# The second attention's context sums, turned round on TensorE: weights stationary, 192 features streaming

## The chip, the cores and the metric

The kernel runs on one NeuronCore of a Trainium2 chip. The metric is the device time of one execution in microseconds; three executions of the kernel before took 1021.9, 1022.61 and 1025.26 us, so the median is 1022.61 us. The trace that is read below is of a fourth execution, taken by the profiler.

## The reference, cut to what matters

A block of 256 tokens of 256 features passes through six sublayers, each added to the residual x: a cross attention over 4096 context rows of 192 features, a self attention, a quantised feed-forward, the second cross attention with a state-space convolution and a feed-forward inside it, a gated recurrence, and a mixture of 32 experts. The change lies in the second cross attention (`_L1_xattn_ref`), of which this is the part that matters:

```python
Q = (x_text @ Wq).reshape(Bb, Tt, H, DH)
K = (x_vision @ Wk).reshape(Bb, Gg, H, DH)
scores = jnp.einsum('bthd,bghd->bhtg', Q, K) / np.sqrt(DH)
scores = jnp.where(vision_mask[:, None, None, :], scores, -jnp.inf)
topv, topi = jax.lax.top_k(scores, K_TOP)
probs = jax.nn.softmax(topv, axis=-1)
attn = jnp.zeros_like(scores).at[bi, hi, ti, topi].set(probs)
attn_mean = attn.mean(axis=1)
V = x_vision @ Wv
c_t = jnp.einsum('btg,bgd->btd', attn_mean, V)
c_t = c_t * text_mask[..., None]
x = layernorm(x_text, g_norm_in, b_norm_in)
scale_in, shift_in = jnp.split(c_t @ W_film_in + b_film_in, 2, axis=-1)
x = x * (1.0 + mod_gate * scale_in) + mod_gate * shift_in
y = s4d(x, ...)
```

There are 256 tokens, 4096 context rows of 192 features and 4 heads; each head keeps its 32 highest scores per token, and `attn_mean` is the mean of the four sparse rows of weights.

## The kernel before, in words

Each engine has its own instruction stream, written out by hand, and the engines meet only at semaphores. An engine takes its stream strictly in order, so a step that waits holds up all that stands behind it.

**The second attention** works on half heads: n = 0 to 7 is one tile of 128 tokens (t = n // 4) of one head (h = n % 4). For each n:

- TensorE computes scores of 128 tokens against 4096 rows in 8 chunks of 512 (`masked_scores`, L816 in fp32, and L818, which adds the mask in bf16).
- ScalarE copies each chunk out of PSUM (`keep_scores`, L1068), through four banks.
- VectorE finds the 32 highest (`find`: 64 instructions of L1631, then L1635 to L1639). TensorE adds up a count of them (L828), and VectorE reads that count (`settle`, L1661) and goes on.
- ScalarE takes exponentials of all 4096 scores (L1077), VectorE zeroes what is not in the top (`weigh_top`, L1673), ScalarE scales by the reciprocal sum (L1090 or L1093), and GpSimd (L1258), for the last two n VectorE (L1688, L1693), adds the four heads of a token tile up in AM, 128 tokens by 4096 rows.

**The context sums.** Instead of V the kernel weighs the context itself: it needs zc = context' x AM' (192 features by 256 tokens), which is then multiplied by Wv (L839). AM stands by tokens and has to be turned first. `weigh_context(t)` does it for one token tile in 8 groups of 4 key tiles (a key tile is 128 context rows). Group g is 4 transposes (L792) into bank 4 or 5; ScalarE copies them to AMT, two buffers in the unused tile wqkv (`keep_turned`, L998); and `context_sum` (L805) adds the key tiles up in banks 6 and 7. TensorE's order is transposes 0 and 1, sums 0, transposes 2, sums 1, and so on, up to sums 6 and 7 in a row.

In the kernel before, `context_sum` has the context as the stationary operand. The 192 features don't fit in 128 columns, so each key tile takes two matmuls: one with 128 stationary columns into bank 6 and one with 64 into bank 7, each streaming 128 tokens of AMT. That is 64 matmuls for a token tile. Each fp32 matmul is two rows of the trace, each with its own weight load.

```python
for c, w in ((0, P), (1, C1)):
    last = nc.tensor.matmul(bank(6 + c)[0:w, t * P:(t + 1) * P], ctxn[:, kt, c * P:c * P + w],
                            AMT[:, g % 2, u, :], start=(kt == 0), stop=(kt == KT - 1))
```

**Where the two calls stand.** On TensorE `weigh_context(0)` stands after the count of n = 5 and ahead of `masked_scores(7)`, so the scores of the last half head and the count of n = 6 queue behind all of it. On ScalarE the eight copies of `keep_turned(0)` stand ahead of the scaling of n = 4 (L1090), the exponentials of n = 5 (L1077) and `keep_scores(7)`. `weigh_context(1)` comes after everything else of the attention; behind it ScalarE copies zc out of banks 6 and 7 (L1100, L1101), and TensorE applies Wv (L839), the modulations (L694) and the convolution (L731, L850). In the middle of `keep_turned(1)`, after group 4, ScalarE takes the square root of the layer norm "xin" (L278), with a table load.

**What waits for zc_ready.** TensorE ahead of L839, VectorE ahead of the modulation, and the sync engine's queue, which then issues the loads of W1, W2, the shared expert and all 32 experts.

Of the kernel before, what the change touches and what calls it, by code (L numbers as in the profile page):

```python
# [17 lines left out]
P = 128  # L18
T = 256
TT = T // P  # L20
D = 256
M = 4096
CD = 192
C1 = CD - P
KT = M // P
# [29 lines left out]
def perceiver_kernel(nc, A, out):  # L55
    ctx = ExitStack()
    with ctx:
        sems = {}

        def S(name):  # L60
            if name not in sems:
                sems[name] = ctx.enter_context(nc.semaphore(name))
            return sems[name]

        def sb(name, shape, dt=F32, scope=None):
            return (scope or ctx).enter_context(nc.sbuf_tensor(name, shape, dt))
# [18 lines left out]
        ident = sb("ident", [P, P])  # L85
# [60 lines left out]
        zc = sb("zc", [P, 2, T])  # L146
# [15 lines left out]
        bqkv = sb("bqkv", [P, 3 * D])  # L162
# [41 lines left out]
        ctxn = sb("ctxn", [P, KT, CD], F32, big)  # L204
# [14 lines left out]
        cand, cand_left = (v[:, :, :].rearrange("p t d -> p (t d)") for v in (y, zT))  # L219

        mask8, mask8b = bqkv[0:8, 0:512], cT[:, 0, :].bitcast(BF16)
        q1 = [w[:, k, :] for w in (wo, wout) for k in range(2)]

        AMT = wqkv[:, :, 0:4 * P].rearrange("p n (u t) -> p n u t", u=4)
# [23 lines left out]
        bank = lambda b: PS[:, b, :]  # L248
# [84 lines left out]
        def _(sp):  # L333
# [94 lines left out]
            def load(to, rows_, done):  # L428
                sp.dma_start(to, rows_).then_inc(S(done), 16)
# [83 lines left out]
            load(ctxn[:, :, :], A["ctx"].rearrange("(k p) c -> p k c", p=P), "ctxn_in")  # L513
            load(mask8, rows_scratch[0].rearrange("(c k) -> c k", c=8), "mask8_in")

            sp.wait_ge(S("zc_ready"), 2)
            load(w1[:, :, :], rows2(A["L1_xattn_W1"]), "w12_in")
            load(w2[:, :, :], rows2(A["L1_xattn_W2"]), "w12_in")
            load(sgu[:, :, :, :], A["sguT"].rearrange("p (k g i) -> p k g i", k=2, g=2), "shared_in")
# [10 lines left out]
        def _(pe):  # L530
# [21 lines left out]
            for m in range(2):  # L552
                for k in range(2):
                    last = nc.tensor.matmul(bank(5)[:, m * T:(m + 1) * T], wq[:, k, m * P:(m + 1) * P], zT[:, k, :],
                                            start=(k == 0), stop=(k == 1))
# [18 lines left out]
            for n in range(16):  # L574
# [4 lines left out]
                for d in range(LA):  # L579
                    last = nc.tensor.matmul(o[:, d, :], UV[:, s, d, 0:LA], UV[:, s, d, LA:2 * LA],  # L580
                                            start=True, stop=True)
# [98 lines left out]
            for t in range(TT):  # L680
                for k in range(2):
                    last = nc.tensor.matmul(bank(t)[:, 0:D], zT[:, k, t * P:(t + 1) * P], wo[:, k, :],
                                            start=(k == 0), stop=(k == 1))
# [26 lines left out]
            for t in range(TT):  # L710
                for c in range(2):
                    for k in range(2):
                        last = nc.tensor.matmul(bank(2 * t + c)[:, 0:384], zT[:, k, t * P:(t + 1) * P],
                                                wqkv[:, k, c * 384:(c + 1) * 384], start=(k == 0), stop=(k == 1))
# [4 lines left out]
            for c in range(CH):  # L719
                if c >= 2:  # L720
                    pe.wait_ge(S("k1_kept"), c - 1)
                for k in range(2):
                    last = nc.tensor.matmul(bank(4 + c % 2), wk1[:, k, :], ctxT2[:, k, c * 512:(c + 1) * 512],
                                            start=(k == 0), stop=(k == 1))
# [16 lines left out]
            for n in range(2):  # L741
                for k in range(2):
                    b = (4 + k if n == 0 else 6 + k)
                    for i, r in enumerate(FR):
                        last = nc.tensor.transpose(bank(b).bitcast(BF16)[:, i * P:i * P + r],
                                                   wint[0:r, n, i, k * P:(k + 1) * P], identb[0:r, 0:r])
                    last.then_inc(S("wT_full"), 1)
            for m in range(2):
                pe.wait_ge(S("wT_kept"), m + 1)
                for i, r in enumerate(FR):  # L750
                    last = nc.tensor.transpose(bank(4 + m).bitcast(BF16)[0:r, i * P:(i + 1) * P],
                                               wdint[:, m, i * P:i * P + r], identb[:, :])
# [9 lines left out]
            for i, r in enumerate(FR):  # L762
                for n in range(2):
                    for k in range(2):
                        last = nc.tensor.matmul(bank(i)[0:r, n * T:(n + 1) * T], guT[:, n, k, i * P:i * P + r],
                                                xqT[:, k, :], start=(k == 0), stop=(k == 1))
                last.then_inc(S("gu_full"), 1)
            pe.wait_ge(S("hq_ready"), 1)
            for m in range(2):
                for i, r in enumerate(FR):  # L770
                    last = nc.tensor.matmul(bank(6)[:, m * T:(m + 1) * T], wdT[0:r, i, m * P:(m + 1) * P],
                                            hq[0:r, i, :], start=(i == 0), stop=(i == 5))
# [6 lines left out]
            for k in range(2):  # L779
                last = nc.tensor.matmul(bank(5)[:, 0:T], wq1[:, k, :], zT[:, k, :], start=(k == 0), stop=(k == 1))  # L780
# [18 lines left out]
            def context_sum(t, g):  # L799
                pe.wait_ge(S("AMT_kept"), 8 * t + g + 1)  # L800
                pe.wait_ge(S("ctxn_in"), 16)
                for u in range(4):
                    kt = 4 * g + u
                    for c, w in ((0, P), (1, C1)):
                        last = nc.tensor.matmul(bank(6 + c)[0:w, t * P:(t + 1) * P], ctxn[:, kt, c * P:c * P + w],  # L805
                                                AMT[:, g % 2, u, :], start=(kt == 0), stop=(kt == KT - 1))
                last.then_inc(S("zc_full"), 1)

            def masked_scores(n):
# [15 lines left out]
            for n in range(8):  # L825
# [3 lines left out]
                                 start=True, stop=True).then_inc(S("count_full"), 1)  # L829
# [3 lines left out]
                    masked_scores(n + 2)  # L833
            weigh_context(1)
            pe.wait_ge(S("zc_ready"), 2)
            pe.wait_ge(S("film_in"), 16 * 18)
            for m in range(2):
                for k in range(2):
                    last = nc.tensor.matmul(bank(0)[:, m * T:(m + 1) * T], wv1[:, k, m * P:(m + 1) * P], zc[:, k, :],  # L839
                                            start=(k == 0), stop=(k == 1))  # L840
# [7 lines left out]
            for t in range(TT):  # L848
                for f in range(4):
                    last = nc.tensor.matmul(bank(5)[:, t * D:(t + 1) * D], dftT[:, f, t * P:(t + 1) * P], Yf[:, f, :],  # L850
                                            start=(f == 0), stop=(f == 3))
# [3 lines left out]
            for m in range(8):  # L855
                for k in range(2):
                    last = nc.tensor.matmul(bank(m // 2)[:, m % 2 * T:(m % 2 + 1) * T], w1[:, k, m * P:(m + 1) * P],  # L857
                                            zT[:, k, :], start=(k == 0), stop=(k == 1))
                if m % 2 == 1:
                    last.then_inc(S("h1_full"), 1)  # L860
            for m in range(8):
                if m % 2 == 0:
                    pe.wait_ge(S("Gh_ready"), m // 2 + 1)
                for t in range(TT):
                    last = nc.tensor.matmul(bank(4 + t)[:, 0:D], Gh[:, m, t * P:(t + 1) * P], w2[:, m, :],
                                            start=(m == 0), stop=(m == 7))
# [5 lines left out]
            for n, w in enumerate((wgg, wgc)):  # L872
                for m in range(2):
                    for k in range(2):
                        last = nc.tensor.matmul(bank(n)[:, m * T:(m + 1) * T], w[:, k, m * P:(m + 1) * P], zT[:, k, :],
                                                start=(k == 0), stop=(k == 1))
# [6 lines left out]
            for t in range(TT):  # L883
                for k in range(2):
                    last = nc.tensor.matmul(bank(7)[:, t * E:(t + 1) * E], zT[:, k, t * P:(t + 1) * P], router[:, k, :],
                                            start=(k == 0), stop=(k == 1))
# [32 lines left out]
            for n in range(E + 4):  # L919
                if n == 2:  # L920

                    pe.wait_ge(S("wtok"), 1)
                    for t in range(TT):
                        last = nc.tensor.transpose(bank(7)[0:2 * E, t * P:(t + 1) * P],
                                                   wtok[:, t, :], ident[:, :])
# [7 lines left out]
        def _(act):  # L933
# [5 lines left out]
            for i in range(4):  # L939
                for u in range(4):  # L940
                    c, m = 2 * i + u // 2, u % 2
# [67 lines left out]
            def copy(to, frm, waits, done):  # L1009
                for name, v in waits:  # L1010
                    act.wait_ge(S(name), v)
                nc.scalar.copy(to, frm).then_inc(S(done), 1)  # L1012
# [34 lines left out]
            for m in range(2):  # L1047
                last = nc.scalar.activation(zT[:, m, :], bank(6)[:, m * T:(m + 1) * T], ACT.Copy,
                                            scale=small[:, 56 + m:57 + m])
# [7 lines left out]
            for h in range(4):  # L1057
                hs = slice(32 * h, 32 * h + 32)
                last = nc.scalar.copy(q1[h][hs, :], bank(5)[hs, 0:T])
# [14 lines left out]
            for n in range(8):  # L1074
                t, h = divmod(n, 4)
# [21 lines left out]
                if g == 4:  # L1097
                    ln_sqrt(act, "xin")
            act.wait_ge(S("zc_full"), 16)
            nc.scalar.copy(zc[:, 0, :], bank(6)[:, 0:T]).then_inc(S("zc_ready"), 1)  # L1100
            nc.scalar.copy(zc[0:C1, 1, :], bank(7)[0:C1, 0:T]).then_inc(S("zc_ready"), 1)  # L1101
            copy(cT[:, :, :], bank(0), [("feature_proj", 2)], "feature_kept")
            ln_sqrt(act, "ln4")
            keep_features(act, zT, 6, "ln4")
            for m in range(8):
                act.wait_ge(S("h1_full"), m // 2 + 1)
                last = nc.scalar.activation(Gh[:, m, :], bank(m // 2)[:, m % 2 * T:(m % 2 + 1) * T], ACT.Gelu,
                                            bias=b1[:, m:m + 1])
# [7 lines left out]
            for n, (to, f) in enumerate(((gt, ACT.Sigmoid), (cd, ACT.Tanh))):  # L1116
                act.wait_ge(S("gru_full"), n + 1)
                for m in range(2):
                    last = nc.scalar.activation(to[:, m, :], bank(n)[:, m * T:(m + 1) * T], f, bias=bgc[:, n, m:m + 1])
# [167 lines left out]
        def _(dve):  # L1287
# [10 lines left out]
            for b in (6, 7):  # L1298
                last = nc.vector.memset(bank(b)[:, 0:T], 0.0)
# [209 lines left out]
            for t in range(TT):  # L1509
                for c in range(2):  # L1510
                    last = tt(qkv[:, t, c * 384:(c + 1) * 384], bank(2 * t + c)[:, 0:384], bqkv[:, c * 384:(c + 1) * 384], ALU.add)
# [33 lines left out]
            for w, a in rows_of:  # L1545
                last = ts(w, w, small[:, 16 + a:17 + a], QMAX, ALU.mult, ALU.min)
# [165 lines left out]
            def modulate(v, fm):  # L1712
                link(tt(v, fm[:, :, 0:D], v, ALU.mult))
                link(tt(v, v, fm[:, :, D:2 * D], ALU.add))

            dve.wait_ge(S("zc_ready"), 2)
            modulate(z[:, :, :], modulation(0, 1, bfi[:, :], "film_in_full"))
            nc.vector.sem_inc(S("conv_ready"), 1)
            link(tt(y[:, :, :], z[:, :, :], both(dskip[:, :]), ALU.mult))
# [19 lines left out]
            for t in range(TT):  # L1739
                last = tt(xt[:, t, :], xt[:, t, :], bank(4 + t)[:, 0:D], ALU.add)  # L1740
# [8 lines left out]
            for m in range(2):  # L1749
                last = nc.vector.tensor_tensor_scan(cT[:, m, :], gt[:, m, :], cd[:, m, :], 0.0, ALU.mult, ALU.add)  # L1750
# [19 lines left out]
            for t in range(TT):  # L1770
                last = ts(wtok[:, t, 0:E], rt[:, 2, t, :], small[:, 88 + t:89 + t], 2.5, ALU.mult, ALU.mult)
# [100 lines left out]
```

## Time and profile before

| | |
|---|---|
| three executions | 1021.9, 1022.61, 1025.26 us |
| the profiled execution | 1019.34 us |
| its span, first to last instruction | 1017.6 us |
| TensorE busy | 684.5 us (67%) |
| VectorE busy | 664.0 us (65%) |
| ScalarE busy | 444.0 us (44%) |
| GpSimd busy | 243.4 us (24%) |
| context sums (L805), matmul rows | 256 rows, 70.3 us busy |
| mean granted TensorE clock | 0.80 of full speed |

The span is 1.7 us shorter than the profiled execution's own time. The busy share of an engine is an average over stages with different limits, so the rows that count are those of the two stretches in which the context sums run, from 717 to 782 us and from 813 to 847 us. The granted clock has two levels, 1.2 GHz (0.50 in the tables) and 2.4 GHz (1.00). Matmul rows overlap, since each lasts from its start to the end of its pipeline: the pace is the distance between starts, not the mean duration. "issue" as a releaser means that the engine waited for nothing that the profile shows.

### The profile page before, as it was taken

The numbers are of one execution on the slowest core, as the hardware profiler recorded it, in microseconds if no ns is written. First come the engines' busy times: TensorE is split into PE (matmuls) and PEld (weight loads), VectorE is DVE, ScalarE is ACT, GpSimd is POOL, SyncE is SP. The second block draws the span as 40 slices with busy tenths as digits, with TensorE's granted clock in tenths as the row PEclk, the third lists the DMA queues.
The fourth block names the chain that finished last, engine by engine and source line by source line (L and its number), as shares of the span: only waits on it lengthen the run. The fifth ranks groups of instructions, "written<-read, shape, count | busy, mean of one in ns | idle before, by whom it ended". The sixth has DMA issues, their size and how long they took to land.

```text
span 1017.6 us, 12278 instructions
## 1 busy us (share of the span) xinstructions
PE 684.5 (67%) x4113; PEld 439.6 (43%) x4118; DVE 664.0 (65%) x1417; ACT 444.0 (44%) x744; POOL 243.4 (24%) x183
## 2 busy tenths in 40 slices
PE   6866301389999998983721475745797097747998
PEld 2455201245555555542311232212463064536997
DVE  4899857777777677632785339999904933235776
ACT  2377437426555555560130244466116120225664
POOL 2147435300000000001533000045001200005997
PEclk9977755579999999995865578887657589777999
DMA  8000690133556543437102100000000006800000
GB/s 199 1 22 4 83 108 10 20 46 40 62 63 74 66 56 45 128 89 249 37 0 69 55 1 0 1 0 0 1 0 1 0 1 278 362 0 1 1 2 12
DMA packets 33867, 55.70 MB, mean 55 GB/s; under 512 B 13416, under 2 KB 28520, under 8 KB 31600
## 3 DMA queue, kind: packets, MB, share of 16 engines
q1 hardware_dynamic: 33808, 54.94, 25.5%
q8 instruction: 33, 0.54, 0.2%
q14 instruction: 26, 0.21, 0.1%
HBM read 38.90 MB, written 1.31 MB: 40 GB/s over the span
## 4 chain that ended last, share of the span: by engine, by line
DVE 25%; PE 17%; issue 4%; POOL 3%; ACT 3%; DVEq 0%; ACTq 0%; POOLq 0%
PE PS L805 7%; DVE y L1631 6%; DVE EB L1673 3%; POOL prod L1241 3%; DVE m L1635 2%; PE PS L816 2%; DVE h_part L1779 2%; DVE euc L1795 2%; DVE zT L1637 2%; ACT h_part L1012 1%; DVE hw L1796 1%; PE PS L792 1%; DVE euc L1794 1%; PE PS L694 1%; PE PS L857 1%
## 5 line engine op out<-in xcount | busy, mean ns | idle before, releaser
L1423 DVE TENSOR_REDUCE mxp<-PS 128x1 f32<-128x1024 f32 x128 | 150.9, 1220 | 64.8 <-PE PS L591 64.8
L1006 ACT ACTIVATE prob<-PS 128x512 f32<-128x512 f32 x256 | 139.1, 595 | 97.9 <-PE PS L599 94.3
L599 PE MATMUL PS<-qst,kst 128*128 128x256 f32 x512 | 98.8, 305 | 15.1 <-DMA qst<-rows 11.0
L599 PEld LDWEIGHTS PS<-qst,kst 128*128 128x128 f32 x512 | 76.0, 190 | 53.0 <-ACT prob L1006 29.0
L591 PE MATMUL PS<-kst,qst 128*128 128x512 f32 x256 | 93.7, 453 | 1.5 <-DVE mxp L1423 1.5
L580 PE MATMUL PS<-UV 128*16 128x16 f32 x512 | 16.3, 186 | 97.7 <-POOL UV L1212 60.5
L1258 POOL TENSOR_TENSOR AM<-AM,EB 128x4096 f32<-128x4096 f32 x4 | 35.5, 8863 | 182.9 <-ACT EB L1093 182.9
L1631 DVE MAX8 y<-Asc 128x8 f32<-128x64 f32 x512 | 65.6, 206 | 15.1 <-ACT Asc L1068 14.9
L805 PE MATMUL PS<-wqkv,ctxn 128*128 128x128 f32 (+1 forms) x256 | 70.3, 400 | 4.5 <-ACT wqkv L998 4.5
L616 PE MATMUL PS<-prob,vst 128*17 128x256 f32 x1024 | 68.6, 386 | 0.9 <-ACT prob L1006 0.9
L1228 POOL MEMSET wraw<- 64x512 f32 x1 | 0.5, 519 | 272.8 <-DVE zT L1488 272.8
L897 PE MATMUL PS<-z_part,gu_part 128*128 128x256 f32 x432 | 61.7, 295 | 5.8 <-POOL gu_part L1268 5.6
L897 PEld LDWEIGHTS PS<-z_part,gu_part 128*128 128x128 f32 x432 | 55.9, 197 | 7.1 <-issue 6.3
L580 PEld LDWEIGHTS PS<-UV 128*16 128x16 f32 x512 | 14.7, 101 | 101.4 <-POOL UV L1212 64.0
L591 PEld LDWEIGHTS PS<-kst,qst 128*128 128x128 f32 x256 | 42.4, 204 | 33.2 <-issue 17.4
L1673 DVE SCALAR_TENSOR_TENSOR EB<-Asc,m,EB 128x4096 f32<-128x4096 f32 x8 | 35.9, 4485 | 30.5 <-ACT EB L1077 30.2
L805 PEld LDWEIGHTS PS<-wqkv,ctxn 128*128 128x128 f32 (+1 forms) x256 | 42.9, 219 | 29.7 <-issue 21.5
L816 PE MATMUL PS<-k1T,wout 128*128 128x512 f32 x64 | 43.4, 768 | 14.1 <-ACT Asc L1068 13.6
L1068 ACT ACTIVATE Asc<-PS 128x512 f32<-128x512 f32 x64 | 36.6, 595 | 35.2 <-PE PS L818 27.4
L816 PE MATMUL PS<-k1T,wo 128*128 128x512 f32 x64 | 38.1, 680 | 18.4 <-ACT Asc L1068 16.6
L1268 POOL TENSOR_TENSOR gu_part<-gup,gu_part 128x512 fp32r<-128x512 f32 x32 | 46.9, 1466 | 3.4 <-ACT gu_part L1012 3.2
L285 PE MATMUL PS<-ident,z 128*128 128x128 f32 x32 | 8.4, 413 | 57.2 <-DVEq L1570 19.8
(337 smaller groups left out, 1343.2 us busy)
## 6 DMA issues: line engine op xcount, KB each, us to landing
kst<-k_hi SPq DMA_DIRECT2D x32, 256.0 KB, 6.5
gup<-in_gupT_dram SPq DMA_DIRECT2D x4, 2048.0 KB, 23.9
kst<-k_lo SPq DMA_DIRECT2D x16, 256.0 KB, 8.6
down<-in_downT_dram SPq DMA_DIRECT2D x4, 1024.0 KB, 25.9
ctxn<-in_ctx_dram SPq DMA_DIRECT2D x1, 3072.0 KB, 11.1
ctxT<-in_ctxT_dram SPq DMA_DIRECT2D x4, 512.0 KB, 5.7
opart<-ostage SPq DMA_DIRECT2D x128, 16.0 KB, 2.1
ctxT<-in_ctxT_dram SPq DMA_DIRECT2D x1, 2048.0 KB, 13.2
```

Source lines behind the costliest of these rows:

```text
L591: last = nc.tensor.matmul(bank(2 * (s % 2) + u), qst[:, h % 4, t * P:(t + 1) * P], kst[:, h // 2 % STACKS, c * 1024 + u * 512:c * 1024 + ( ...
L599: last = nc.tensor.matmul(bank(4 + j % 2)[:, u * T:(u + 1) * T], kst[:, h // 2 % STACKS, (2 * j + u) * P:(2 * j + u + 1) * P], qst[:, h % ...
L616: last = nc.tensor.matmul(bank(6 + par)[b:b + HD + 1, 0:T], vst[:, kt, p * 2 + par, :], prob[:, j % BUFS, u * T:(u + 1) * T], start=(kt < ...
L805: last = nc.tensor.matmul(bank(6 + c)[0:w, t * P:(t + 1) * P], ctxn[:, kt, c * P:c * P + w], AMT[:, g % 2, u, :], start=(kt == 0), stop=(k ...
L816: nc.tensor.matmul(bank(c % 4), q1[h][:, t * P:(t + 1) * P], k1T[:, c * 512:(c + 1) * 512], start=True, stop=False)
L897: last = nc.tensor.matmul(bank(n % 3)[:, g * T:(g + 1) * T], gu_part[:, n % 3, wp, k, g * I:(g + 1) * I], z_part[:, zp, k, :], start=(k + ...
L1006: nc.scalar.activation(prob[:, i % BUFS, :], bank(4 + i % 2), ACT.Exp, scale=HD ** -0.5)\
L1068: nc.scalar.activation(Asc[:, n % 3, c * 512:(c + 1) * 512], bank(c % 4), ACT.Copy, scale=32 ** -0.5)\
L1268: nc.gpsimd.tensor_tensor(parts[:, 1], gu_of(n), parts[:, 0].bitcast(F32), ALU.subtract)\
L1423: nc.vector.reduce_max(mxp[:, n, s:s + 1], PS[:, 2 * (s % 2):2 * (s % 2) + 2, :].rearrange("p a b -> p (a b)"), AX).then_inc(S("s_free"), 1)
L1631: last = nc.vector.max(cand[:, 8 * c:8 * c + 8], a[:, PART * c:PART * (c + 1)])
L1673: link(stt(EB[:, s, :], Asc[:, n % 3, :], m8[:, s, TOP - 1:TOP], EB[:, s, :], ALU.is_ge, ALU.mult, accum_out=small[:, 68 + s:69 + s]))
```

## The change

`context_sum` swaps its operands: the turned weights AMT (128 keys by 128 tokens) are stationary and 192 features of the context stream past. A key tile is one matmul instead of two, into bank 6 for t = 0 and bank 7 for t = 1, and the sums stand by tokens (128 tokens by 192 features). Since L839 needs them by features, both are copied to a new view zct (in the tile bqkv, which is not in use then), turned by four transposes into banks 4 and 5, and copied to zc. The count of zc_ready goes from 2 to 4, and who waited for 2 on the sync engine's queue, TensorE and VectorE waits for 4.

```diff
+        zct = bqkv[:, 0:TT * CD].rearrange("p (t c) -> p t c", t=TT)
...
-            sp.wait_ge(S("zc_ready"), 2)
+            sp.wait_ge(S("zc_ready"), 4)
...
                 for u in range(4):
                     kt = 4 * g + u
-                    for c, w in ((0, P), (1, C1)):
-                        last = nc.tensor.matmul(bank(6 + c)[0:w, t * P:(t + 1) * P], ctxn[:, kt, c * P:c * P + w],
-                                                AMT[:, g % 2, u, :], start=(kt == 0), stop=(kt == KT - 1))
+                    last = nc.tensor.matmul(bank(6 + t)[:, 0:CD], AMT[:, g % 2, u, :], ctxn[:, kt, :],
+                                            start=(kt == 0), stop=(kt == KT - 1))
                 last.then_inc(S("zc_full"), 1)
...
             weigh_context(1)
             pe.wait_ge(S("zc_ready"), 2)
+            for c, w in ((0, P), (1, C1)):
+                for t in range(TT):
+                    last = nc.tensor.transpose(bank(4 + c)[0:w, t * P:(t + 1) * P], zct[:, t, c * P:c * P + w], ident[:, :])
+                last.then_inc(S("zc_full"), 1)
+            pe.wait_ge(S("zc_ready"), 4)
...
             act.wait_ge(S("zc_full"), 16)
-            nc.scalar.copy(zc[:, 0, :], bank(6)[:, 0:T]).then_inc(S("zc_ready"), 1)
-            nc.scalar.copy(zc[0:C1, 1, :], bank(7)[0:C1, 0:T]).then_inc(S("zc_ready"), 1)
+            for t in range(TT):
+                nc.scalar.copy(zct[:, t, :], bank(6 + t)[:, 0:CD]).then_inc(S("zc_ready"), 1)
+            act.wait_ge(S("zc_full"), 17)
+            nc.scalar.copy(zc[:, 0, :], bank(4)[:, 0:T]).then_inc(S("zc_ready"), 1)
+            act.wait_ge(S("zc_full"), 18)
+            nc.scalar.copy(zc[0:C1, 1, :], bank(5)[0:C1, 0:T]).then_inc(S("zc_ready"), 1)
...
-            dve.wait_ge(S("zc_ready"), 2)
+            dve.wait_ge(S("zc_ready"), 4)
```

On TensorE the first token tile stands between the count of n = 5 (L828) and the scores of n = 7 (L816). PS<-wqkv,ctxn is a sum whose second-named operand, the context, is stationary; the last two numbers are output rows and streamed columns. Before, up to the third group of transposes:

```order
L828 MATMUL PS<-small 1x1
L792 MATMUL PS<-ident,AM 128x128 x8
L805 MATMUL PS<-wqkv,ctxn 128x128
L805 MATMUL PS<-wqkv,ctxn 64x128
L805 MATMUL PS<-wqkv,ctxn 128x128
L805 MATMUL PS<-wqkv,ctxn 64x128
...
L792 MATMUL PS<-ident,AM 128x128 x4
```

And of the change, the same place on TensorE, where transposes are L793:

```order
L828 MATMUL PS<-small 1x1
L793 MATMUL PS<-ident,AM 128x128 x8
L805 MATMUL PS<-ctxn,wqkv 128x192 x4
L793 MATMUL PS<-ident,AM 128x128 x4
L805 MATMUL PS<-ctxn,wqkv 128x192 x4
```

The eight alternating sums of a group have become four of one shape, and the order of groups and transposes has stayed.

ScalarE's stream at the second token tile, from the copies of turned weights (AMT lies in wqkv) to the copy behind Wv, before:

```order
L998 COPY wqkv<-PS 128x512 x5
L278 ACT_TABLE_LOAD
L278 ACTIVATE sd<-mv,eps 128x2
L998 COPY wqkv<-PS 128x512 x3
L1100 COPY zc<-PS 128x256
L1101 COPY zc<-PS 64x256
L1012 COPY cT<-PS 128x512
```

And of the change, the same place on ScalarE (zct lies in bqkv):

```order
L1003 COPY wqkv<-PS 128x512 x5
L279 ACT_TABLE_LOAD
L279 ACTIVATE sd<-mv,eps 128x2
L1003 COPY wqkv<-PS 128x512 x3
L1106 COPY bqkv<-PS 128x192 x2
L1108 COPY zc<-PS 128x256
L1110 COPY zc<-PS 64x256
L1017 COPY cT<-PS 128x512
```

Two copies of 192 features have come in. TensorE's stream of the change behind the second token tile, with the four new transposes (L838) ahead of Wv (L844, which was L839):

```order
L793 MATMUL PS<-ident,AM 128x128 x4
L805 MATMUL PS<-ctxn,wqkv 128x192 x8
L838 MATMUL PS<-ident,bqkv 128x128 x2
L838 MATMUL PS<-ident,bqkv 64x128 x2
L844 MATMUL PS<-zc,wv 128x256 x4
```

Before, L839 stood straight behind the last sum. Nothing else has moved on any engine.

## Rows read from the trace of the kernel before

**Rows 1.** The chain that ended last, 722 to 783 us; start us, us, what
```profile
722.74 5.46 PE PS L805 x16
728.19 1.05 PE PS L792 x4
729.24 5.09 PE PS L805 x16
...
759.90 10.47 PE PS L805 x32
770.38 2.01 PE PS L816 x2
...
781.48 0.13 PE PS L828 x2
...
782.75 8.12 DVE y L1631 x64
```

**Rows 2.** The same chain, 813 to 847 us
```profile
813.46 1.97 PE PS L792 x8
...
825.15 0.59 PE PS L792 x4
825.74 2.93 PE PS L805 x16
...
845.90 0.37 ACT zc L1100
846.27 0.27 ACT zc L1101
```

**Rows 3.** Timeline of the weight loads (PEld), 728 to 731 us; in brackets the idle time before
```profile
728.82 0.55 PEld L805 LDWEIGHTS PS<-wqkv,ctxn 128*128 128x128 f32 x2
729.59 0.29 PEld L805 LDWEIGHTS PS<-wqkv,ctxn 128*64 128x64 f32 x2 [0.22 <-issue]
730.21 0.50 PEld L805 LDWEIGHTS PS<-wqkv,ctxn 128*128 128x128 f32 x2 [0.33 <-issue]
```

**Rows 4.** The chain, fp32 matmuls of one shape at the high clock: 512 and 256 columns
```profile
777.18 0.86 PE PS L816 x2
...
888.27 6.92 PE PS L865 x32
```

**Rows 5.** Timeline, weight loads of the router: 128 columns each, 32 columns streaming
```profile
918.21 1.78 PEld L885 LDWEIGHTS PS<-router,zT 128*128 128x128 f32 x8 [1.08 <-ACT zT L291]
```

**Rows 6.** Timeline, transposes at the high and at the low clock
```profile
717.11 1.09 PE L792 MATMUL PS<-ident,AM 128*128 128x128 f32 x8
...
876.28 1.12 PE L285 MATMUL PS<-ident,z 128*128 128x128 f32 x4 [6.85 <-DVE z L272]
```

**Rows 7.** Stretches: us, PE, PEld, DVE, ACT, POOL busy (x), granted clock, DMA share, GB/s
```profile
722.70:770.40 47.70, 47.66 (x153) 29.93 (x153) 16.62 (x78) 11.19 (x9) 0.00 (x0) 0.50 0.00 1
813.40:822.80 9.40, 9.34 (x33) 6.35 (x33) 7.11 (x16) 1.76 (x3) 0.00 (x0) 0.50 0.00 0
822.80:845.90 23.10, 23.06 (x128) 15.09 (x128) 2.29 (x5) 4.51 (x8) 0.00 (x0) 1.00 0.00 1
593.90:597.50 3.60, 3.34 (x4) 1.48 (x6) 0.00 (x0) 0.60 (x1) 0.00 (x0) 0.50 0.00 0
...
878.00:884.20 6.20, 6.13 (x14) 4.83 (x15) 0.00 (x0) 2.14 (x4) 0.00 (x0) 0.50 1.02 431
```

**Rows 8.** Timeline of VectorE, 737 to 782 us
```profile
737.53 0.08 DVE L1639 DVE_READ_ACCUMULATOR zT<-y,m,small 128x1 f32 x1
767.84 4.49 DVE L1673 SCALAR_TENSOR_TENSOR EB<-Asc,m,EB 128x4096 f32<-128x4096 f32 x1 [30.22 <-ACT EB L1077]
...
772.68 0.21 DVE L1677 TENSOR_SCALAR small<-small,tmask 128x1 f32<-128x1 f32 x1
781.74 0.17 DVE L1661 COPY small<-PS 1x1 f32<-1x1 f32 x1 [8.85 <-PE PS L828]
```

**Rows 9.** Timeline, ScalarE's copy of a score chunk
```profile
779.37 0.60 ACT L1068 ACTIVATE Asc<-PS 128x512 f32<-128x512 f32 x1 [0.48 <-PE PS L818]
```

**Rows 10.** Groups by form, 722.7 to 770.4 us: count | busy us, mean ns | idle before
```profile
L805 PEld LDWEIGHTS PS<-wqkv,ctxn 128*128 128x128 f32 x64 | 16.4, 317 | 13.0 <-issue 8.2 <-ACT wqkv L998 4.8
```

## The prediction

> **What bounds the kernel now.** I read the busy shares first: TensorE 67%, VectorE 65%, neither a bound for the whole span. So I went to the chain of waits around the changed lines. In [rows 1] the reader is to see that the chain runs on TensorE without a break from the first context sum at 722.74 us to the count at 781.48 + 0.13 us, and only then goes to VectorE's search at 782.75. The context sums of the first token tile and the scores of n = 7 behind them are the path. In [rows 2] the chain is on TensorE again from 813.46 to 845.90 us, then on ScalarE's two copies. The same work has two prices: four key tiles (16 rows of L805) take 5.09 us in [rows 1] and 2.93 us in [rows 2]. [Rows 7] say why: the granted clock was 0.50, the lower level of 1.2 GHz, over all 47.7 us of the first tile, and in the second it rose to 1.00 (2.4 GHz) 9.4 us after the transposes began.
>
> Then I asked what TensorE does in those 5.09 us. A pass is one of the two rows of an fp32 matmul. 256 streamed columns of one shape take 6.92 / 32 = 0.216 us a pass at the high clock, 512 take 0.43 [rows 4]; so 128 take 0.108, at the low clock 0.213. A key tile has four passes, 0.85 us low, but takes 1.29: the 47.64 us from 722.74 to 770.38, less six groups of transposes of 1.05, over 32 key tiles [rows 1]. The rest is in [rows 3]: the loads that follow transposes (128 stationary columns after 128) come with no idle time ahead of them, but each change from 128 stationary columns to 64, or back, has 0.22 or 0.33 us of idle loader in front, and the first load of the new shape is not hidden. The router's eight loads of 128 columns, under streams of 32, take 1.78 us, 0.22 each [rows 5]: with one shape throughout, the load alone costs no more than a pass of 128 columns.
>
> **The change part by part.** *Context sums.* The change has one shape, 128 stationary, 192 streaming. A pass is 192 columns: 1.5 x 0.108 = 0.162 us high, 0.32 low, longer than a hidden load (0.22 low). A key tile is two passes, a group of four key tiles 8: 2.56 us low, 1.30 high, where four now take 5.09 and 2.93. *Transposes.* These also stop following a 64-column load: bounds are 1.05 us low as now [rows 1] and half of 8 in 1.09 us, so 0.54 high [rows 6]; pace alone gives 4 x 0.213 = 0.85 low. I take 0.85 low and 0.43 high. ScalarE's copy between transposes and sums (0.6 us) has a group of sums and one of transposes to hide under, 3.4 us low and 1.7 high.
>
> *The clock.* Dense work found the clock low and had it high after 3.6 us (L816) and after 6.2 us (L857) [rows 7]. I take 5 us from the first sum, the middle; the bounds are 3 us, just under the shortest seen, and never, as in the first tile now.
>
> *First tile.* Eight groups of sums and six of transposes are 8 x 2.56 + 6 x 0.85 = 25.6 us low. With 5 us low and the rest high: 5 + 20.6 / 2 = 15.3 us, against 47.6 now. TensorE is through at 738.0 instead of 770.4. But that is not all gain, as something else is late next. ScalarE's exponentials of n = 5 stand behind its copies: they end 767.84 - 759.90 = 7.9 us after the last transposes [rows 1, 8]. In the change the last transposes end at 722.7 + 5 + (6 x 3.41 - 5) / 2 = 735.5, so the exponentials at 743.4. VectorE, idle from its search's end at 737.6 for 30.2 us now [rows 8], is idle for 6, and its weighing (5.05 us from 767.84 to 772.89) ends at 748.5. Meanwhile TensorE has made four chunks of scores of n = 7 and stands, all four banks full, until ScalarE has copied the first, 0.6 us [rows 9], at 744.0. The other four chunks at 0.86 + 0.22 us [rows 4] end at 748.3, and from the end of scores to the next search now takes 782.75 - 781.48 = 1.3 us [rows 1]. The search starts at 749.7 instead of 782.75: **33.0 us**. ScalarE's scaling and GpSimd's addition of n = 5 start behind the same chunks as now, and shift along.
>
> *Second tile.* The two first groups of transposes take 1.8 us as now. Then the same 25.6 us low, the clock high after 5: 1.8 + 15.3 = 17.1 us, against 845.90 - 813.46 = 32.4: **15.3 us**. ScalarE's square root with table load in the middle takes under a group's time and is hidden.
>
> *The tail.* Now two copies, 845.87 to 846.58 with the waits, 0.7 us [rows 2]. In the change two copies of 192 columns (at most the same 0.64), then four transposes, from 0.59 us [rows 2] to 1.12 [rows 6], the second pair beside the first copy, then the two copies again, and three handovers of 0.04: 1.9 to 2.4 us. It adds 1.2 to 1.7, I take **1.4**. All of it is on the path. The loads of W1, W2 and the experts queue behind zc_ready on the sync engine's queue and start later after the last sum by the same 1.4 us; so does all that reads them, so their distances stay. VectorE's layer norm of "xin" is ready before in both kernels.
>
> Sum: 33.0 + 15.3 - 1.4 = 46.9 us. The profiled execution's own 1019.34 us (span 1017.6 + 1.7) becomes 972.4. It lay 3.3 us under the median of the runs shown; with that the forecast is **975 us** in terms of the median.
>
> Two rules of the Trainium skill speak against this size. "TensorE: Matmul & The Clock Gate", section "Part 2: What happens when you issue a matmul", says that the next tile's weights load while this tile's matmul runs. By that rule the present sums would cost their streams alone, 0.85 us low a key tile, and the swap would be worth 32 x (0.85 - 0.64) = 7 us in the first tile instead of 22 at one clock; this trace disagrees for alternating shapes (1.29 us) and agrees for one shape [rows 4, 5]. The other is with the rivals.
>
> **The rivals.**
> - *The clock stays low through both tiles.* For it: it did so for 47.7 us in the first tile, with TensorE never idle [rows 7]. Against it: the second tile rose with the sparser form, and so did L816 and L857. Price: sums end at 748.3, scores of n = 7 behind them take the 11.1 us of [rows 1], search at 760.7: 22.0; second tile 27.4 us: 5.0; tail -1.7. That is 25.3 gained, 997 by the median; if one tile alone stays low, about 986. The Trainium skill, same page, section "Part 4: PE-mode transpose", says that the high clock doesn't engage for transposes; by that rule this rival gains weight, while here the clock rose in the second tile with transposes among the sums.
> - *The idle time is not of the change of shape, but of each matmul with short streams.* A key tile then keeps between half and all of its 1.29 - 0.85 = 0.44 us of idle time: 0.86 to 1.08 low. At half, the first tile takes 8 x 3.44 + 6 x 1.05 = 33.8 us for 47.6, with the scores behind it as now: 14 gained. The second gains in proportion, some 8, the tail costs 1.4: 21 gained, 1002 by the median, and at the whole 0.44 about 1013. Against it: [rows 3], the loads behind transposes.
> - *Slower: the turned weights can't be loaded beside a stream of 192 columns.* Each pass would be 0.32 stream, 0.32 load [rows 10] and the 0.33 idle of [rows 3] in series: 0.97, a key tile 1.94 for 1.29 now. The first tile costs 32 x 0.65 = 21 us more; the second, with the clock kept low, 8 x 7.76 + 6.3 + 1.8 = 70 for 32.4; with the tail some 60 slower, 1083. It decides from 0.65 us a pass on. Against it: [rows 4], where loads of 128 columns vanish under streams of 256.
> - *Nothing gained:* another wait holds the search at 782 us. Nothing in the rows waits there but ScalarE and TensorE, both freed.
>
> **How the numbers follow.** The forecast has 0.72; one tile alone low 0.12; both low 0.06; idle stays 0.05; slower 0.02; nothing 0.03. The forecast's own range is 966 (clock up after 3 us in both, no 3.3 us between profile and median) to 984 (clock falls back at the pause at 742 us and later stages meet it lower). With one tile low, to 990: that holds about 0.8. A measurement tells 0.3%, 3 us, from no change: faster 0.96, same 0.02, slower 0.02.
>
> **What would show it.** Right: in the profile after, L805 as 128 rows, weight loads with no idle time between them, groups of four key tiles at 2.6 us low and 1.3 high; the clock at 1.00 within 6 us of the first sum; VectorE's wait for the exponentials down from 30.2 to about 6 us; the search of n = 7 at about 750 us; from last sum to Wv 2.1 us. Wrong: idle loaders between equal shapes, a clock of 0.50 through either tile, or a new wait ahead of the search.

## The result, and the profile after

| | before | after |
|---|---|---|
| executions, median | 1022.94 us (1021.9 to 1025.26, 4 runs) | 971.87 us (970.98 to 977.2, 4 runs) |
| the profiled execution | 1019.34 us | 971.58 us |
| its span | 1017.6 us | 969.8 us |
| TensorE busy | 684.5 us | 635.1 us |
| matmul rows of L805 | 256 | 128 |

The ratio is 0.951, with a 95% interval of 0.947 to 0.955: 51 us less by the medians, 47.8 us less between the two spans. Where a ratio stands with an interval, here and below, executions more than 1.5% longer than the shortest of the same kernel are left out of it; medians and ranges hold all executions.

The chain that ended last, of the kernel after, 722 to 750 us, answers to [rows 1]; start us, us, what:

```profile
722.39 2.93 PE PS L805 x8
725.32 0.85 PE PS L793 x4
726.18 1.87 PE PS L805 x8
728.04 0.44 PE PS L793 x4
728.48 1.30 PE PS L805 x8
...
735.00 0.45 PE PS L793 x4
...
735.96 3.71 ACT AM L1095
739.67 3.60 ACT EB L1082
743.26 0.50 ACT Asc L1073
...
743.80 1.12 PE PS L816 x2
...
748.37 0.13 PE PS L828 x2
...
749.64 8.12 DVE y L1640 x64
```

Four key tiles are 8 passes and take 1.30 us at the high clock, where 16 passes took 2.93 [rows 2]. A pass is 0.163 us. The chain is no longer on TensorE from end to end: from the end of the last transposes at 735.45 us it goes over ScalarE's scaling and exponentials, back to TensorE for the last four chunks of scores, and reaches VectorE's search at 749.64 us. VectorE's waits in this stretch, and TensorE's weight loads, are the other half of the reading. Waits of the kernel after, 722 to 750 us (engine and line, what for, us in total, times, longest):

```profile
DVE EB L1682 <- ACT EB L1082: 6.1, 1, 6.1
ACT wqkv L1003 <- DVE small L1686: 5.2, 1, 5.2
...
PE PS L805 <- ACT wqkv L1003: 4.5, 1, 4.5
```

The 30.2 us of [rows 8] have become 6.1. The other two rows are not in the prediction. ScalarE's first copy of turned weights waits 5.2 us for VectorE's reciprocal, and behind it TensorE waits 4.5 us ahead of its first sum. The kernel before has the same pause; the last experiments come back to it. The timeline of the weight loads, kernel after, 727 to 731 us, for [rows 3]:

```profile
728.21 1.28 PEld L805 LDWEIGHTS PS<-ctxn,wqkv 128*128 128x128 f32 x8
729.46 0.52 PEld L793 LDWEIGHTS PS<-ident,AM 128*128 128x128 f32 x4
```

No load has idle time in front, so eight loads merge into one row. The granted clock, kernel after, in stretches of the two tiles (columns as in [rows 7]):

```profile
722.40:727.20 4.80, 4.80 (x16) 4.71 (x17) 4.27 (x35) 1.02 (x2) 0.00 (x0) 0.50 0.01 2
727.20:737.80 10.60, 10.60 (x73) 10.49 (x73) 9.79 (x44) 4.67 (x6) 0.00 (x0) 1.00 0.01 2
780.30:785.20 4.90, 4.85 (x18) 4.54 (x19) 4.90 (x8) 1.17 (x2) 0.00 (x0) 0.50 0.00 0
785.20:796.90 11.70, 11.70 (x80) 11.34 (x78) 4.49 (x13) 4.98 (x8) 0.00 (x0) 1.00 0.01 1
```

It rose 4.8 us after the first sum in the first tile, and 2.9 us after it (782.32) in the second. In the two further traces of this same kernel it rose after 5.5 and 4.4 us in the first tile, and after 3.3 and 2.7 in the second. The chain of the kernel after in the second tile, for [rows 2]:

```profile
780.35 1.97 PE PS L793 x8
782.32 2.75 PE PS L805 x8
...
794.34 2.62 PE PS L805 x16
796.98 0.55 ACT bqkv L1106 x2
...
797.57 0.45 PE PS L838 x2
798.05 0.37 ACT zc L1108
798.42 0.27 ACT zc L1110
...
798.74 2.01 PE PS L844 x8
```

The 47.8 us between the spans are made up as follows, each a difference of starts in the two chains:

- Ahead of the first sum: 0.35 us (722.74 to 722.39).
- First sum to search of n = 7: 60.01 before, 27.25 after: 32.8 us.
- That search to the transposes of the second tile: 30.71 in both.
- Second tile, first transposes to last sum: 32.4 before (813.46 to 845.87), 16.6 after (780.35 to 796.96): 15.8 us.
- Last sum to Wv: 0.71 before, 1.78 after: -1.07 us.
- From Wv to the end: 171.0 before, 171.1 after.

### The profile page after: what moved, and what is told of

The parts are those of the page before. It is cut to its first block, busy times and chain, and to the rows that moved or that the text cites. A ratio compares the mean times of both kernels' runs of the same rounds, so it can differ in the third digit from the quotient of the medians.

```text
span 969.8 us, 12037 instructions
## 1 busy us (share of the span) xinstructions
PE 635.1 (65%) x3994; PEld 419.0 (43%) x3994; DVE 663.5 (68%) x1417; ACT 443.7 (46%) x746; POOL 241.2 (25%) x183
## 4 chain that ended last, share of the span: by engine, by line
DVE 27%; PE 12%; ACT 4%; issue 4%; POOL 3%; DVEq 0%; ACTq 0%; POOLq 0%
DVE y L1640 6%; DVE EB L1682 3%; POOL prod L1250 3%; PE PS L805 2%; DVE m L1644 2%; DVE h_part L1788 2%; DVE euc L1804 2%; DVE zT L1646 2%; ACT h_part L1017 1%; DVE hw L1805 1%; PE PS L816 1%; DVE euc L1803 1%; PE PS L695 1%; PE PS L862 1%; PE PS L902 1%
## 5 line engine op out<-in xcount | busy, mean ns | idle before, releaser
L600 PE MATMUL PS<-qst,kst 128*128 128x256 f32 x512 | 99.5, 307 | 15.5 <-DMA qst<-rows 11.7
L1640 DVE MAX8 y<-Asc 128x8 f32<-128x64 f32 x512 | 65.6, 211 | 15.5 <-ACT Asc L1073 15.2
L816 PE MATMUL PS<-k1T,wout 128*128 128x512 f32 x64 | 40.6, 721 | 16.6 <-ACT Asc L1073 16.6
L816 PE MATMUL PS<-k1T,wo 128*128 128x512 f32 x64 | 38.7, 690 | 18.2 <-ACT Asc L1073 16.6
L1277 POOL TENSOR_TENSOR gu_part<-gup,gu_part 128x512 fp32r<-128x512 f32 x32 | 46.9, 1466 | 3.4 <-ACT gu_part L1017 3.2
L540 PE MATMUL PS<-ctxT,wk 128*128 128x512 f32 x64 | 31.6, 657 | 14.0 <-DMA ctxT<-in_ctxT_dram 9.9
L1082 ACT ACTIVATE EB<-Asc,small 128x4096 f32<-128x4096 f32 x8 | 29.6, 3698 | 19.9 <-DVE small L1676 19.9
```

The source lines that it names most:

```text
L600: last = nc.tensor.matmul(bank(4 + j % 2)[:, u * T:(u + 1) * T], kst[:, h // 2 % STACKS, (2 * j + u) * P:(2 * j + u + 1) * P], qst[:, h % ...
L816: nc.tensor.matmul(bank(c % 4), q1[h][:, t * P:(t + 1) * P], k1T[:, c * 512:(c + 1) * 512], start=True, stop=False)
L1277: nc.gpsimd.tensor_tensor(parts[:, 1], gu_of(n), parts[:, 0].bitcast(F32), ALU.subtract)\
L1640: last = nc.vector.max(cand[:, 8 * c:8 * c + 8], a[:, PART * c:PART * (c + 1)])
```

## The experiments

The theory was that each change of the number of stationary columns costs, and that the swap gains mostly because it leaves one shape. The rivals were that the change of output bank, or a short stream in itself, costs it. The first four kernels ran on one chip, on which the kernel before took 1021.64 us by the median of seven executions. Six of them lie between 1018.33 and 1028.46 us and one at 1001.75. What an edit is said to bring is the distance to that median; to the shortest execution it is 20 us less.

**One shape, operands not swapped.** The kernel before, with 64 features computed twice:

```diff
+                if t == 0 and g == 0:
+                    pe.wait_ge(S("top_found"), 6)
...
-                    for c, w in ((0, P), (1, C1)):
-                        last = nc.tensor.matmul(bank(6 + c)[0:w, t * P:(t + 1) * P], ctxn[:, kt, c * P:c * P + w],
+                    for c, f in ((0, 0), (1, C1)):
+                        last = nc.tensor.matmul(bank(6 + c)[:, t * P:(t + 1) * P], ctxn[:, kt, f:f + P],
...
-            nc.scalar.copy(zc[0:C1, 1, :], bank(7)[0:C1, 0:T]).then_inc(S("zc_ready"), 1)
+            nc.scalar.copy(zc[0:C1, 1, :], bank(7)[C1:P, 0:T]).then_inc(S("zc_ready"), 1)
```

The count of L828 moves to column 256 of bank 7, and VectorE reads it there. The new wait lets that reading come ahead of the first sum.

> The kernel before, but the second matmul of a key tile takes context features 64 to 191 (128 stationary columns, 64 of them computed twice) instead of 128 to 191. Still two matmuls a key tile, streams of 128 columns, banks 6 and 7 in turn. The one new wait (for the count of n = 5 to be read) costs about 0.6 us in the first tile. Theory of the prediction (the change of stationary shape costs the idle loader): passes of 0.213 us low and 0.108 high without idle, a group of four key tiles 3.4 low and 1.7 high for 5.1 and 2.9; with the clock up within 6 us in both tiles the first tile's 47.6 us become about 19, the second's 32.4 about 21, and the span is about 976 us. Rival (the change of output bank, or a short stream in itself, costs it): groups stay at 5.1 and 2.9 us and the span at 1017 to 1018 us. If the shape is right but the clock stays low, about 1000 us.

Measured: 978.28 us by the median (977.35 to 980.24, 4 runs), span 975.6. The chain of this kernel in the first tile, its weight loads there, and the first group of its second tile:

```profile
721.11 3.75 PE PS L807 x16
724.86 0.65 PE PS L792 x4
725.51 1.79 PE PS L807 x16
727.29 0.44 PE PS L792 x4
```

```profile
727.46 1.86 PEld L807 LDWEIGHTS PS<-wqkv,ctxn 128*128 128x128 f32 x16
```

```profile
783.51 3.42 PE PS L807 x16
```

The same number of matmuls and loads, with more columns loaded and the banks still in turn, takes 1.79 us a group instead of 2.93 at the same clock, 0.112 us a pass, and its loads have merged into rows of 16. Both rivals fall. A change of shape costs (2.93 - 1.79) / 7 = 0.16 us at the high clock, seven changes lying inside a group. At the low clock a group is 3.42 us instead of 5.09, so some (5.09 - 3.42) / 7 = 0.24; this is an estimate, as the 3.42 us are of the first group of a tile, and their last 0.2 us ran at the high clock. The transposes behind a group no longer follow 64 columns and give a second reading of one change: 0.59 - 0.44 = 0.15 us high, 1.05 - 0.85 = 0.20 low. What in the engine costs this time, no run shows.

**Fewer changes of shape.** The kernel before, with the two loops of a group exchanged:

```diff
-                for u in range(4):
-                    kt = 4 * g + u
-                    for c, w in ((0, P), (1, C1)):
+                for c, w in ((0, P), (1, C1)):
+                    for u in range(4):
+                        kt = 4 * g + u
```

> The kernel before, but within a group of four key tiles first the four matmuls with 128 stationary columns, then the four with 64: same matmuls, two changes of shape a group instead of eight. Theory: 16 passes of 0.213 us low and one change inside of about 0.2: 3.6 us low, 1.8 high, transposes 1.05 and 0.59 as before; with the clock up within 6 us the span is about 978 us; with the clock low through the first tile about 993 us. Rival (each matmul with a short stream pays): 5.1 and 2.9 us a group, 1018 us.

Measured: 982.17 us by the median (977.48 to 983.31, 4 runs), span 979.8. The chain of this kernel:

```profile
727.21 1.91 PE PS L805 x16
729.12 0.59 PE PS L792 x4
729.71 1.91 PE PS L805 x16
```

One change inside a group instead of seven: 1.91 us, 0.12 over the 1.79 of one shape, and the transposes behind 64 columns keep their 0.59. An exchange of two loops alone brings 39 us on a chip on which the swap brings 49. Not all of it is the idle loader. The first tile, from its first sum to the scores, takes 21.3 us here (722.43 to 743.72) for 47.6. Eight groups at 1.0 us less each would be 8 us at the high clock, and by an estimate from this kernel's first group (3.98 us for 5.46) 12 at the low one. The rest is the clock: it rose 4.5 us after the first sum here, and never in this tile of the kernel before.

**Streams shorter than a load.** The changed kernel, with each key tile in two streams of 96 features. Not shown: the same wait and moved count as in the first experiment, and ScalarE's two copies, which gather the halves from both banks:

```diff
-                    last = nc.tensor.matmul(bank(6 + t)[:, 0:CD], AMT[:, g % 2, u, :], ctxn[:, kt, :],
-                                            start=(kt == 0), stop=(kt == KT - 1))
+                    for c in range(2):
+                        last = nc.tensor.matmul(bank(6 + c)[:, t * P:t * P + 96], AMT[:, g % 2, u, :],
+                                                ctxn[:, kt, c * 96:(c + 1) * 96], start=(kt == 0), stop=(kt == KT - 1))
```

> The changed kernel, but each key tile's 192 features stream as two matmuls of 96, into banks 6 and 7, each with its own load of the same 128 stationary columns. One shape throughout; streams shorter than a load. Theory: a load of 128 columns (0.21 to 0.22 us low) is the bound of a pass, not the stream of 96 columns (0.16 low, 0.08 high): a group of four key tiles 3.4 us low and 1.7 high, for 2.6 and 1.3 of the changed kernel; span about 977 us. Rival a (the stream alone decides): groups as in the changed kernel, span 970 to 971 us. Rival b (short streams pay an idle part each, whatever the shape): 5 us a group low, above 1010 us.

Measured: 981.75 us by the median (980.28 to 983.54, 4 runs), span 979.0. The chain of this kernel, second tile:

```profile
784.08 3.55 PE PS L808 x16
787.63 0.85 PE PS L793 x4
...
791.71 1.76 PE PS L808 x16
793.48 0.44 PE PS L793 x4
```

The same 192 columns a key tile cost 1.76 us a group and not 1.30: 0.110 us a pass, and 0.22 low. The router's passes take 0.22 low under streams of 32 [rows 5], so the stream does not set this time; what both have in common is the load of 128 fp32 columns. Rival a falls, and so does rival b, which wanted 5 us a group low. In the changed kernel the stream of 192 columns (0.163 us) covers that load with 0.05 us to spare; that it is above the load is part of what the swap gains.

**The changed kernel again.**

> The changed kernel as it is, for comparison on the same chip: span 969 to 971 us, ratio to the kernel before 0.951.

Measured: 972.71 us by the median (972.2 to 975.68, 4 runs), span 970.3. Its median is 0.952 of the kernel before's 1021.64 on that chip, and 0.971 of the kernel before's shortest execution there, 1001.75.

**The wait that the profile after showed.** ScalarE's eight copies of the first tile stand behind two waits for VectorE's reciprocal that they don't need; here they go ahead of them. The same edit in the changed kernel and in the kernel before:

```diff
+                if n == 4:
+                    for g in range(8):
+                        keep_turned(act, 0, g)
                 act.wait_ge(S("r_ready"), n + 1)
                 act.wait_ge(S("r_ready"), n + 1)
                 if h == 0:
-                    if t == 1:
-                        for g in range(8):
-                            keep_turned(act, 0, g)
```

In the changed kernel:

> The changed kernel, but ScalarE's eight copies of turned weights of the first tile stand ahead of its two waits for VectorE's reciprocal of n = 4, which they don't need. The first copy then starts when the first transposes are done, at about 717.3 us instead of 721.8, and the first sum at about 718 instead of 722.4. If that wait holds the tile, the search of n = 7 starts 4 to 6 us earlier (745.5 us if TensorE's clock falls at 720 us as now, 743.3 if it stays high, since VectorE's own work, 737.2 + 5.1 + 1.0, is then the bound), and the span is 963.5 to 966 us. Rival: TensorE's start doesn't matter because something else holds the search; then the span stays at 970 us.

Measured: 969.74 us by the median (967.58 to 971.0, 6 runs), span 968.1; beside it the changed kernel took 972.40 us (970.25 to 977.4, 6 runs):

> The changed kernel as it is, beside the two others on the same chip: span about 970 us, 972 us by the median.

On this chip the kernel before took 1023.01 us by the median of eleven executions, from 1006.37 to 1024.67. Against it the ratio was 0.957 (0.950 to 0.964) with the move and 0.960 (0.952 to 0.968) without it. The chain of the kernel with the move, and the clock over its first tile:

```profile
724.79 8.12 DVE y L1639 x64
...
739.02 4.50 DVE EB L1681 x2
...
745.11 8.12 DVE y L1639 x64
```

```profile
719.80:732.90 13.10, 13.09 (x88) 12.96 (x89) 11.83 (x70) 5.72 (x8) 0.00 (x0) 1.00 0.01 3
```

The chain no longer leaves VectorE, and the clock stays high over the whole tile. From the start of one search to the start of the next are 20.3 us; in the trace of the changed kernel on the same chip they are 26.3. So some 6 us are there, the upper end of the 4 to 6 expected. The span, 968.1 us, is still over the 963.5 to 966 forecast, and only 2.7 us are left between the medians. The two sets overlap at 970.25 to 971.0, so a gain is likely and not settled. The two traces differ by 3.5 us: the search of n = 6 began 2.7 us later with the move (724.71 for 722.06), and the search before it as well (704.03 for 701.38), which lies ahead of the moved copies, so the delay is not their work. From Wv to the end they took 174.1 us with the move and 174.2 without, where the kernel after had taken 171.1. That stretch varies without the move too. The 16 rows of L855, for one, took 5.14 us in the kernel after and this long with the move:

```profile
811.70 6.71 PE PS L855 x16
```

In the changed kernel on the same chip they took as long:

```profile
815.18 6.77 PE PS L855 x16
```

In the kernel before:

> The same move of ScalarE's copies in the kernel before. If the first tile's sums are the path there from their first to their last, the whole 4.5 us of the earlier start come back: span about 1013 us. Should TensorE's clock not fall in the first tile because it has no pause ahead of it, more: 8 groups at 2.9 and 6 at 0.6 us are 27 us instead of 47.6, and the span is about 993 us. Rival: span stays at 1018 us.

Measured: 991.92 us by the median (990.77 to 994.36, 4 runs), span 991.8. That is 31 us under the kernel before's 1023.01; the ratio, which leaves out most of those eleven, is 0.979 (0.968 to 0.989). The longest of the four is 12 us under the shortest of those eleven. The chain of this kernel, and the clock over its first tile and at the start of its second:

```profile
719.28 3.19 PE PS L805 x16
722.48 0.59 PE PS L792 x4
723.06 2.93 PE PS L805 x16
...
740.65 6.05 PE PS L805 x32
```

```profile
719.20:746.70 27.50, 27.42 (x153) 18.06 (x153) 17.71 (x82) 9.46 (x10) 0.00 (x0) 1.00 0.00 1
787.50:796.80 9.30, 9.30 (x33) 6.30 (x33) 7.03 (x15) 1.76 (x3) 0.00 (x0) 0.50 0.00 0
```

For comparison the kernel before: TensorE's idle time ahead of its first sums, in brackets, and the clock in it:

```profile
722.74 5.46 PE L805 MATMUL PS<-wqkv,ctxn 128*128 128x128 f32 x16 [4.53 <-ACT wqkv L998]
```

```profile
718.20:720.30 2.10, 0.00 (x1) 0.00 (x0) 2.10 (x1) 0.00 (x0) 0.00 (x0) 1.00 0.00 0
720.40:722.70 2.30, 0.00 (x0) 0.00 (x0) 1.60 (x5) 0.60 (x2) 0.00 (x0) 0.50 0.00 0
```

This is the second of the two values expected. The instructions are those of [rows 1] to the last column, but without the pause the clock was high when they began and stayed there: 27.4 us instead of 47.6. In the kernel before the clock fell from 1.00 to 0.50 at 720.4 us, inside the pause and ahead of the first sum. All seven traces with a pause there have the first sum at 0.50, and the two without it at 1.00.

So the swap and the clock can be told apart. From its first sum to the scores, TensorE's first tile took 47.6 us before and 15.5 after (722.39 to 737.88). With the copies early, and the clock high in both, it took 27.4 and 13.1: at one clock shape and stream bring 14 us of the 32, and up to 20 could be had by the clock alone (the two overlap, as the changed tile with its pause still lost 2.4 us to its low start). The medians of the whole kernel say the same: with the copies early the swap is worth 22 us (991.92 to 969.74), and with them late 51.

## Why the prediction was right or wrong

- *Pace of the sums* (forecast 1.30 us a group high, 2.56 low): 1.30 high. Low, only the first group of each tile ran wholly at that clock, 2.93 and 2.75 us, 0.37 and 0.19 over the forecast. In the kernel before the first group of the first tile is longer than the later ones by the same 0.37 (5.46 for 5.09), so 2.56 may hold for the pace; the sum left the longer start out.
- *Its cause, the change of shape*: shown. One shape without the swap gives 1.79 us a group for 2.93, and fewer changes give 1.91. The rival that each short stream pays is refuted by both, and the change of bank by the first, in which the banks stay in turn.
- *The load hidden under 192 columns*: right, and shown from the other side: under 96 columns the load is the bound at 0.110 us a pass. The rival by which the load can't run beside the stream falls.
- *Transposes* (0.85 low, 0.43 high): 0.85 and 0.44.
- *The clock* (up 5 us after the first sum in both tiles, bounds 3 us and never): 4.8 and 2.9 us, the second just outside the bound. One thing was argued that the runs show differently. The prediction took the low clock of the first tile as a property of that tile, with a chance that it stayed. The experiment on ScalarE's waits shows the same matmuls at the high clock over the whole tile: the pause of 4.5 us ahead of them counted. The swap left that pause, and the tile began low as forecast, but nothing in the argument names that pause. What keeps the alternating form low once it has begun low, and lets it rise in the second tile after 9.4 us, no run here settles.
- *What is late next*: right in its order and nearly in its numbers. Exponentials done at 743.27 (743.4), first chunk copied at 743.76 (744.0), count at 748.37 (748.3), search at 749.64 (749.7). First tile 32.8 us for a forecast of 33.0.
- *Second tile*: 15.8 us for 15.3, in part by misses that cancel. The clock rose 2.1 us sooner than taken, which saves 1 us. Against it stand the longer first group (0.19) and the first transposes: the prediction took 1.8 us "as now", while both kernels take 1.97 [rows 2].
- *The tail*: +1.07 us for +1.4, and outside the stated 1.2 to 1.7. The sum counted all four transposes before the last copies, though the sentence beside it has the second pair run beside the first copy. The chain shows 0.45 us for the first two, and the other two are hidden; the copies of 192 columns took 0.55 for at most 0.64.
- *The sum*: 47.5 us for 46.9 in these terms, and a span of 969.8 for 970.7.
- *From the profiled execution to the median*: here the forecast was off. It added 3.3 us to 972.4, since the profiled execution of the kernel before lay that much under its median. That distance did not carry over: after the change the profiled execution (971.58) and the median (971.87) agree. Most of the 3 us between the forecast and the measured median is this term. The kernel before varied more, with executions from 1001.75 to 1028.46 us over three sets, the changed kernel from 970.25 to 977.4. The shortest, 1001.75 us, had the highest mean granted clock of its seven, 0.822 beside 0.79 to 0.81. On the other chip the two shortest, 1006.37 and 1007.52, again had the highest of their eleven, 0.813 and 0.809. A first tile that runs high in some executions would fit it, as that is worth 20 us; no trace of such an execution was taken. If so, the pause does not keep the clock low every time.

The rule of the Trainium skill that the next tile's weights load during this tile's matmul ("TensorE: Matmul & The Clock Gate", "Part 2: What happens when you issue a matmul") agrees with the streams of one shape here, at 0.112 us a pass of 128 columns, and not with the alternating one, at 2.93 / 16 = 0.183. The kernel before was on the side where it doesn't hold.

The sentence of the Trainium skill that the high clock doesn't engage for transposes ("TensorE: Matmul & The Clock Gate", "Part 4: PE-mode transpose") did not decide this case. By the trace of the kernel after, the clock rose 4.8 and 2.9 us after the first sum with four transposes between the groups of sums, and four transposes then took 0.44 us instead of 0.85. Whether transposes alone would raise it, no run here shows.

## What to carry to other kernels

When fp32 matmuls with short streams run slower than their columns, look at the weight loads: idle time in front of those whose number of stationary columns differs from the one before, and none in front of the others, means that the order of shapes is the cost, and exchanging two loops (39 us here) may bring most of what a rewrite brings (49 us). Part of both numbers is the clock, so look at the granted clock of the stretch before the gain is put down to the loads. Choose the operand that streams so that one pass lasts longer than the load of the next. And read the engine's pause ahead of a long stretch: what a waiting neighbour costs is not only the pause, but can be the clock of all that follows.

## What the runs showed that was not expected

- Behind a pause of 4.5 us the first tile of the kernel before took 47.6 us; the same 152 rows took 27.4 us without it. Moving eight copies on ScalarE, with nothing changed on TensorE, took 31 us off the median.
- Of the 51 us of the swap, 22 are left when that pause is gone from both kernels.
- A pass that loads 128 fp32 columns costs 0.110 us at the high clock and 0.22 at the low one, so this time follows TensorE's clock.
- A change between 128 and 64 stationary columns costs 0.12 to 0.16 us high and 0.20 to 0.24 low.
- A saving of 6 us in the chain came out as 2.7 us in the medians and 3.5 between two traces. In those traces the rest is a later start, of stages that lie ahead of the edit.
